# First feed-forward of a two-layer cross-attention kernel: bias sums of the routed blocks on ACT and DVE instead of PE, row statistics in late attention steps, second routing one group sooner

## The diff under test

1. **Routed blocks.** The two bias products of a block leave PE. The expert's up bias (4 columns of 128) is kept beside its weights in `w1` and copied with them (128x516 instead of 128x512). The up result is split over two PSUM banks: ACT applies bias and relu to the first two 128-column parts (two instructions in place of one), DVE to the other two. The down bias is kept on all partitions (`b2_all`), and DVE adds it while it copies the result out of PSUM. PE now waits for ACT's and DVE's parts one by one.

```
-                        nc.tensor.matmul(bank, b1_cols[:, e], sel12[:].rearrange("p a n -> p (a n)"), start=True, stop=False)
+                        wait(pe, s["bh0"], 2 * (k - 1))
+                        wait(pe, s["bh1"], 2 * (k - 1))
...
-                        nc.tensor.matmul(bank, sel3[:], b2_rows[:, e], start=True, stop=False)
-                        pe.wait_ge(s["bh"], k + 1)
                         for hb in range(HB):
+                            pe.wait_ge(s["bh0" if hb < 2 else "bh1"], 2 * k + hb % 2 + 1)
...
-                            nc.scalar.activation(h[:, n % 2, 0], ps[:, U_BANKS[n % 2]], ACT.Relu).then_inc(s["bh"], 1)
+                            for hb in range(2):
+                                nc.scalar.activation(h[:, n % 2, 0, bass.ts(hb, P)], ps[:, U_BANKS[n % 2][0], bass.ts(hb, P)],
+                                                     ACT.Relu, bias=bw[:, n % 2, HID + hb:HID + hb + 1]).then_inc(s["bh0"], 1)
...
+                    def block_hidden(k):
+                        dve.wait_ge(s["bup"], 2 * k + 2)
+                        if k < 2:
+                            dve.wait_ge(s["down"], HB * G)
+                        wait(dve, s["bdown"], k - 1)
+                        for hb in range(2, HB):
+                            nc.vector.tensor_scalar(h[:, k % 2, 0, bass.ts(hb, P)], ps[:, U_BANKS[k % 2][1], bass.ts(hb - 2, P)],
+                                                    bw[:, k % 2, HID + hb:HID + hb + 1], 0.0, ALU.add, ALU.max,
+                                                    ).then_inc(s["bh1"], 1)
```

```
+                        if l == 0 and t >= EARLY_STATS:
+                            u = t - EARLY_STATS
+                            for unit in ((u,) if t < B else range(2 * u - 10, 2 * u - 8)):
+                                if 2 * unit + 1 <= min(t - 4, SCALES_AT[2] - 1):
+                                    dve.wait_ge(s["x_add"], 2 * unit + 2)
+                                    self.half_statistics(dve, unit)
...
+                    if l == 0:
+                        self.inverse_scales(pool, 0)
+                        self.inverse_scales(pool, 1)
...
-                    statistics(0)
-                    statistics(1)
                     norm(0)
+                    norm(1)
+                    self.half_statistics(dve, 14)
+                    self.half_statistics(dve, 15)
+                    norm(2)
+                    norm(3)
                     split_biases()
...
+                    for g in range(5, G):
+                        norm(g)
```

```
+                            if hb == 3 and g < G // 2:
+                                transposes(G // 2 + g)
                             if hb == 1 and 0 < g <= G // 2:
-                                transposes(G // 2 + g - 1)
-                            if hb == 1 and 1 < g <= G // 2 + 1:
-                                logits(G // 2 + g - 2)
+                                logits(G // 2 + g - 1)
...
-                        if g == G // 2 + 2:
+                        if g == G // 2 + 1:
                             prefix(1)
```

More of the change, by code:

```diff
@@ L39 @@
 WARM = 10
+SCALES_AT = (0, 16, 28, 32)
+EARLY_STATS = 22
 V_COLS = 2 * (D + 1)
@@ L142, in build @@
             self.iota8 = self.sb("iota8", [P, 8])
+            self.fbn = self.sb("fbn", [P, 2, 2, 6])
+            self.fmv = self.sb("fmv", [P, B, 2])
+            self.fveps = self.sb("fveps", [P, B])
+            self.fscale = self.sb("fscale", [P, B])
+            self.early = self.sems("f0", "stats mv veps scale")
             self.psum = self.ctx.enter_context(nc.psum_tensor("psum", [P, 8, 512], F32))
@@ L185, in transpose_in, with half_statistics, inverse_scales @@
         return last
+    def half_statistics(self, dve, u):
+        nc, e = self.nc, self.early
+        wait(dve, e["mv"], u - 1)
+        for j in range(2):
+            last = nc.vector.bn_stats(self.fbn[:, u % 2, j], self.x[:, 2 * u + j])
+        last.then_inc(e["stats"], 1)
+        dve.wait_ge(e["stats"], u + 1)
+        for j in range(2):
+            last = nc.vector.bn_aggr(self.fmv[:, 2 * u + j], self.fbn[:, u % 2, j])
+        last.then_inc(e["mv"], 1)
+    def inverse_scales(self, pool, n):
+        nc, e = self.nc, self.early
+        first, end = SCALES_AT[n], SCALES_AT[n + 1]
+        pool.wait_ge(e["mv"], end // 2)
+        nc.gpsimd.tensor_scalar(self.fveps[:, first:end], self.fmv[:, first:end, 1], 1.0 + EPS_RMS, EPS_LN * EPS_RMS,
+                                ALU.mult, ALU.add).then_inc(e["veps"], 1)
+        pool.wait_ge(e["veps"], n + 1)
+        nc.gpsimd.tensor_tensor(self.fscale[:, first:end], self.fveps[:, first:end],
+                                self.half[:, 0:1].to_broadcast([P, end - first]), ALU.pow).then_inc(e["scale"], 1)
     def attention(self, l):
@@ L926, in _ @@
                 def _(pool):
[L927 to L933, removed]
                     def scatter(b):
@@ L964, in _ @@
                     nc.gpsimd.tensor_copy(starts[:], starts_i[:]).then_inc(s["iota"], 1)
[L965 to L968, removed]
-                                                base=-HB * part, pattern=[[-1, HB], [0, P]], channel_multiplier=1,
-                                                ).then_inc(s["sel"], 1)
-                    scales(G // 2)
                     pool.wait_ge(self.cleared_rows, 16 * G)
@@ L976, in _ @@
                         scatter(b)
-                        g = G // 2 + 1 + (b - 2) // 3
-                        if (b - 2) % 3 == 0 and b >= 2 and g < G:
-                            scales(g)
                     pool.wait_ge(s["xn"], G)
@@ L1323, in warm @@
                                              start=True, stop=True)
-                    for _ in range(4):
+                    for _ in range(2):
                         warm()
-                    pe.wait_ge(s["small_in"], 48)
-                    nc.tensor.transpose(ps[0:NE * HB, PFX_BANK, 0:P], b1[:], self.ident[:]).then_inc(s["b1_tr"], 1)
                     transposes(0)
@@ L1379, in block_up @@
                         for hb in range(HB):
-                            last = nc.tensor.matmul(bank[:, bass.ts(hb, P)], bw[:, k % 2, bass.ts(hb, P)], bxT[:, k % 2],
-                                                    start=False, stop=hb == HB - 1)
-                        last.then_inc(s["bup"], 1)
+                            bank = ps[:, U_BANKS[k % 2][hb // 2], bass.ts(hb % 2, P)]
+                            last = nc.tensor.matmul(bank, bw[:, k % 2, bass.ts(hb, P)], bxT[:, k % 2], start=True, stop=True)
+                            if hb % 2 == 1:
+                                last.then_inc(s["bup"], 1)
                     def block_down(k):
```

158 lines of the change are left out of this document (65 added, 93 removed).

## What the kernel has to compute

```
normed = layernorm(x) * rsqrt(mean(layernorm(x)**2) + 1e-8) * norm_weight
shared = relu(normed @ sw1 + sb1) @ sw2 + sb2            # 128 -> 512 -> 128, all rows
probs  = sigmoid(normed @ router_w.T)                    # 8 experts
scores, idx = top_k(probs, 2);  w = scores / (sum(scores) + 1e-6)
routed = sum over the two chosen experts e of
         w_e * (relu(normed @ ew1[e] + eb1[e]) @ ew2[e] + eb2[e])
x = x + shared + routed
```

## Where the time went without the edit

| | us |
|---|---|
| median of 3 runs (lowest, highest) | 760.41 (759.85, 762.28) |
| the profiled execution | 765.32 |
| its span, first to last instruction | 763.6 |
| PE busy in the span | 687.0 (90%) |
| DVE busy | 458.2 (60%) |
| ACT busy | 437.5 (57%) |
| POOL busy | 299.6 (39%) |

### Its profile

How to read it: one execution, slowest core, us unless ns; L and a number is a source line. 1 busy time by engine, 2 the same in 40 slices (tenths; PEclk the granted TensorE clock), 3 DMA queues, 4 the chain that set the end, 5 groups by cost and what they waited for, 6 DMA issues and landing times. The chain is left out here.

```text
span 763.6 us, 19550 instructions
## 1 busy us (share of the span) xinstructions
PE 687.0 (90%) x6885; PEld 522.2 (68%) x6885; DVE 458.2 (60%) x1267; ACT 437.5 (57%) x679; POOL 299.6 (39%) x491
## 2 busy tenths in 40 slices
PE   5888999999969599899999999784899999997997
PEld 5646666666657377799999999771666666665553
DVE  6676887776654322533333444464899987775663
ACT  4346888888834133244444444452688889884442
POOL 5664545441142773573005720046766232112110
PEclk8979999999999899999999999996999999997999
DMA  6686665444112512133123331267454344400011
GB/s 206 103 147 105 133 131 115 103 103 74 36 31 63 199 45 70 49 108 93 55 70 88 108 94 40 68 145 139 106 121 123 83 77 82 69 2 1 29 42 42
DMA packets 72405, 66.77 MB, mean 87 GB/s; under 512 B 8159, under 2 KB 63352, under 8 KB 72056
## 3 DMA queue, kind: packets, MB, share of 16 engines
q1 hardware_dynamic: 57800, 51.88, 30.3%
q0 software_dynamic: 4096, 8.40, 3.9%
q10 hardware_dynamic: 10416, 5.25, 2.5%
HBM read 21.55 MB, written 16.65 MB: 50 GB/s over the span
## 5 line engine op out<-in xcount | busy, mean ns | idle before, releaser
L576 DVE TENSOR_REDUCE a_negmax<-psum 128x4 f32<-128x512 f32 x256 | 164.3, 684 | 7.0 <-PE psum L690 6.3
L443 ACT ACTIVATE temp<-psum 128x1024 f32<-128x1024 f32 x128 | 131.0, 1024 | 19.4 <-PE psum L708 13.2
L690 PE MATMUL psum<-a_k_stack,a_q_stack 96*128 96x256 bf16 x512 | 84.5, 283 | 6.2 <-DVE a_negmax L576 4.5
L722 PE MATMUL psum<-temp,a_v_st 128*18 128x128 f32 x2048 | 81.2, 275 | 7.2 <-issue 3.1
L1393 PE MATMUL psum<-f_w,f_h 128*128 x624 | 87.4, 284 | 0.0
L1380 PEld LDWEIGHTS psum<-f_bxT,f_bw 128*128 128x128 f32 x624 | 82.6, 193 | 6.5 <-issue 3.7
L1380 PE MATMUL psum<-f_bxT,f_bw 128*128 128x128 f32 x624 | 83.1, 277 | 3.3 <-DVE f_bw L1245 3.3
L1051 ACT ACTIVATE f_h<-psum 128x512 f32<-128x512 f32 x78 | 46.6, 597 | 62.2 <-PE psum L1380 62.2
L1245 DVE COPY f_bw<-f_w 128x512 f32 x78 | 34.1, 437 | 79.2 <-PE psum L1380 79.2
L708 PE MATMUL psum<-a_q_stack,a_k_stack 128*128 128x128 bf16 x1024 | 80.1, 222 | 0.7 <-ACT temp L443 0.3
L377 POOL CAST a_nm_cols<-a_negmax 128x16 bf16<-128x16 f32 x64 | 13.6, 212 | 170.9 <-DVE a_negmax L576 170.7
(11 more groups left out here) (204 smaller groups left out, 1258.2 us busy)
## 6 DMA issues: line engine op xcount, KB each, us to landing
a_k_stack<-a_k_parts SPq DMA_DIRECT2D x192, 64.0 KB
a_q_stack<-a_q_parts SPq DMA_DIRECT2D x96, 128.0 KB
xs<-zeros ACTq DMA_DIRECT2D x8, 640.0 KB, 5.2
f_w<-in_f_w SPq DMA_DIRECT2D x18, 256.0 KB, 4.5
scratch<-xs SPq DMA_DIRECT2D x18, 256.0 KB, 3.3
ys<-f_y_out SPq DMA_DIRECT2D x18, 256.0 KB, 2.3
scratch<-in_ctx SPq DMA_DIRECT2D x16, 256.0 KB
x<-in_x SPq DMA_DIRECT2D x8, 256.0 KB, 6.1
```

What stands on the lines that cost most here:

```text
L443: nc.scalar.activation(pt[:, unit].rearrange("p a b t -> p (a b t)"), ps[:, bank:bank + 2].rearrange("p a n -> p (a n)"), ACT.Exp, scale=S ...
L576: nc.vector.tensor_reduce(negmax[:, b % 2, :, 2 * unit:2 * unit + 2].rearrange("p n b -> p b n"), ps[:, P1_BANK + unit % 2].rearrange("p ( ...
L690: last = nc.tensor.matmul(ps[:, P1_BANK + unit % 2, 2 * j * P:2 * (j + 1) * P], q_cols(b, blk, STACK_ROWS), k_cols(b, blk, STACK_ROWS, sli ...
L722: last = nc.tensor.matmul(ps[32 * j:32 * j + V_COLS, PV_BANK, bass.ts(half, P)], v_st[:, b % 2, c0:c0 + V_COLS], pt[:, half, par, j], star ...
```

## A guess before measuring

PE's own work bounds the routed blocks, waits the shared stage and the stretch between. Gains 25.7 - 1.0 + 1.7 + 10.5 + 1.7 + 2.2 = 40.8 us took 765.3 to 724.5, less 4.9 carried over: 719.6 us, range 714 to 732.

## Timing with the edit

New time over old: 0.9534, so faster.

Median 725.65 us (725.01 to 726.44), 761.2 us before beside it (759.85 to 762.28): ratio 0.9534, 95% interval 0.9513 to 0.9555. A ratio leaves out the few executions that took over 1.5% longer than the fastest of the same kernel; a median is of all. The measured time lies inside the forecast's range (714 to 732 us); the forecast itself, 719.6 us, was 6.1 us too low. The profiled execution took 725.96 us with a span of 724.2 us, so it stands at the median, where the one of before stood 4 us above it.

A forecast was written before the change was run, and what follows sets the result against it.

The forecast's parts named there:

- Routed blocks: Without the two bias products on PE a block takes 1.89 us, 0.33 us less; 25.7 us over 78 blocks.
- The 0.06 us put down to the bias product: Down passes' excess over up passes per block, expected to go with the bias product; if it stays, 4.7 us less gain.
- The additions: Routed blocks: additions of gathered results on DVE come ahead of the relu parts; cost 1.0 us, between 0 and 7.5.
- DVE and PE's sequencer as the bound: Rivals in routed blocks: DVE sets 2.10 us a block, 736 us, chance 0.08; PE's six more waits cancel 0.33 us, 745, 0.05.
- The rival: Routed blocks: DVE sets the pace at 2.10 us a block, gain 9.4 us instead of 25.7, time 736; chance 0.08.
- Clock: Start of the routed blocks: a shorter idle stretch ahead keeps PE at 2.4 GHz; gain 1.7 us, 0 as other end.
- Shared stage and the stretch behind it: Scales ahead of scatters end norm waits, gain 10.5 us (9.0 to 11.5); sooner routing shortens the following stretch, 2.2 (1.7 to 2.6).
- The new waits: Shared stage: group 4's logits wait for slots, group 0's add stands behind three norms; 1.0 us, between nothing and 2.5.
- Start of ffn0: Norms start 3.4 us sooner, but ACT's first copy waits for the up biases' transfer; gain 1.7 us, at worst nothing.
- one of the prediction's own signs of being wrong: Start of ffn0: ACT's first copy waiting long for the bias transfer would show the prediction wrong; no size given.
- Attention(0) statistics: Statistics calls hide in DVE's idle time ahead of `add_x`, scales on POOL hidden: cost nothing; without cover 8.8 us.
- The carried difference: Whole kernel: the profiled execution stood 4.9 us above the median of the runs; carried over, 724.5 became 719.6 us.

The follow-up runs named there:

- the doubled copy: Changed kernel with one more 128x516 copy on DVE in each of the 78 routed blocks, writing a tile nothing reads: 728.98 us in one execution.
- the place of POOL's scales: Changed kernel with the last scale on POOL put behind six scatters of the first half again: 736.77 us in one execution.
- the order of the routing: Changed kernel with the second half's routing on DVE and PE's prefix product one group later again: ratio 0.9581, 730.69 us; stretch between the stages 3.90 us.
- the wait moved: Changed kernel with ACT's wait for the up biases' transfer put behind its first two copies of the transposes: 720.6 us, ratio 0.9439.
- the pad: Changed kernel with an unused tile of 416 bytes per partition behind the four row-statistics tiles, making the offset 1024 bytes: 721.42 us, ratio 0.945.
- the two pads: Kernel before with 608 unused bytes per partition ahead of the attention's tiles: ratio 1.0066; changed kernel with 416 behind the row-statistics tiles: ratio 0.945.

## Looking back

### Why the prediction was right, and where it was not

**Routed blocks: right.** 148.02 us over 78 blocks are 1.90 us each, forecast 1.89. The 0.06 us put down to the bias product did go with it (down passes 0.89 us). Without the 1.7 us put down to the clock a block took (174.55 - 1.7) / 78 = 2.216 us before and 1.898 us after, so 0.318 us less where 0.33 was taken, 24.8 us of 25.7. The additions cost nothing where 1.0 us was taken (PE idles for 0.01 us in all), so the sum of the two, 24.7, was met: two misses of about 1 us that cancel, which is luck.

**DVE and PE's sequencer as the bound: fell**, the first by the doubled copy, the second by PE without a gap. The rival took 0.49 us of bare register steps and a bare start of 0.31 us, 2.10 us a block. The steps lay bare for 0.25 us, and from its relu parts (342.82) to the end of the result (344.30) DVE needs 1.48 us of a block's 1.90 us; the doubled copy fills the 0.42 us that is left without lengthening the block. In steps with additions less is left.

**Clock: right**, and it did not have to be so. With a stretch of 3.90 us the clock fell to 1.2 GHz for 3.4 us of the blocks, with 1.89 us it did not; the blocks took 1.6 us longer for it (149.60 for 148.02). Where between the two stretches the fall sets in, no run shows. The Trainium skill, TensorE: Matmul & The Clock Gate, Part 1 (The HAM clock gate), says that activity releases the throttled state. The trace agrees: at 0.50 PE was busy for all of 3.40 us, and 1.00 followed.

**Shared stage and the stretch behind it: right in mechanism and size** (11.2 for 10.5, 2.1 for 2.2). The experiments part them: the place of POOL's scales is the first, the order of the routing the second. No PE wait for a norm is left. The new waits cost 0.5 us in all (60.61 - 60.12), for 1.0 taken, and they are one of the two that were named, the logits that wait for the slots:

```profile
PE psum L1292 <- DVE slots L1179: 0.5, 1, 0.5
```

**Start of ffn0: the term failed.** "I take the middle, 1.7 us" stood between nothing and 3.4 us. The transfer's landing left nothing, which was the lower end, and the time that PE spent at 1.2 GHz was not in the term at all. ACT's long wait for the bias transfer was one of the prediction's own signs of being wrong. With the wait moved, the start gives 5.1 us (18.44 to 13.36), above the upper end: some 1.8 us of it is clock (0.87, where the same stretch before had 0.81).

**Attention(0) statistics: right for the instructions, wrong for the storage.** "Cost nothing" holds for DVE and POOL. But the step priced instructions alone, and the tiles they write moved every tile behind them by 608 bytes. No term of the sum had this. It came with 4.4 us at one wait in attention(1); its price is some 3 us by the traces, 4.2 us by the medians with the pad and without it (721.42 and 725.65), and 5 to 6 us by the ratios of the two pads (0.7 and 0.8%).

**The carried difference: failed.** 4.9 us were carried over from the profiled execution to the median. They belonged to that one execution, which had more of its first 90 us at 1.2 GHz (0.89 of the clock, 0.94 after); the profiled execution after stands 0.3 us above its median. Without them the forecast was 724.5 us for an execution that took 725.96. In the spans this hid the loss of attention(1): 39.4 us against a forecast of 40.8, with +5.4 and -5.6 us in it that no term foresaw. In the medians it doesn't hide: 35.5 us. The three large terms (blocks, shared stage, between the stages) came as forecast. That the time still lies in the range with the losses at the start of ffn0 and in attention(1) is in part luck: the range reached up to 732 for other causes.

### What to carry to other kernels

Before adding a tile ahead of others, look at what their addresses become: rows of 1024 bytes that went from SBUF to SBUF by transfer took less time here when they began at a multiple of 256 bytes, and a pad costs only its bytes (160 a partition were enough). Put a wait at its first reader and not at the head of an engine's list, and put work that other engines wait for ahead of a queue of slow issues. Either mend (the pad, or the later wait) beats both kernels here, at 0.945 and 0.944 of the time before.

### What the runs showed that was not expected

- Transfers of 1024-byte rows from SBUF to SBUF kept their queue busy 10 to 11% longer at 96 or 128 bytes past a multiple of 256, at the same packets and bytes.
- A wait of 2.8 us at the start of a stage cost some 5 us: behind it PE ran at 1.2 GHz for longer (0.72 against 0.87 of the clock over the stage's start without the wait).
- Stretches at 1.2 GHz in which no line of the program differs came out unlike from execution to execution: attention(0) from 213.9 to 219.3 us. A difference of 5 us between two traces of this kernel can be that alone, so a stretch is to be compared over several traces before it is explained.
